# Pacing Pool's sort rows by TensorE's steps in a two-layer graph transformer

## What was changed

48 of the bias rows are issued in the second half of the features, three per step of TensorE; then one per step of `scored`, five per four steps of `scored2`, two per step of the first 32 of `q_scored`. The edge rows start behind them, two per step of `q_scored`: 7 chunks in place of 16. The other 25 chunks are issued in the edge attention, 12 rows per step, where the power of tile t-2 now stands behind the fourth row of step t. The number of rows and their contents stay.

```diff
-EARLY_CHUNKS = 16
+EARLY_CHUNKS = 7
...
+        FIRST_ROWS = 48
+
+        def scatter_bias(c):
+            POOL.indirect_dma_start(
+                out=sorted_bias, out_offset=bass.IndirectOffsetOnAxis(ap=place[:, 0, c:c + 1], axis=0),
+                in_=rec0[:, c, :], in_offset=None).then_inc(*sc_bias.up(16))
...
-            for c in range(EC):
+            for c in range(FIRST_ROWS):
                 if c % 8 == 0:
                     POOL.wait_ge(*added.at(c // 8 + 1))
-                POOL.indirect_dma_start(
-                    out=sorted_bias, out_offset=bass.IndirectOffsetOnAxis(ap=place[:, 0, c:c + 1], axis=0),
-                    in_=rec0[:, c, :], in_offset=None).then_inc(*sc_bias.up(16))
+                if c % 3 == 0:
+                    POOL.wait_ge(*fed.at(17 + c // 3))
+                scatter_bias(c)
...
                 for c in range(i * CH, (i + 1) * CH):
+                    ahead(c - first * CH)
                     POOL.indirect_dma_start(
                         out=sorted_edge, out_offset=bass.IndirectOffsetOnAxis(ap=place[:, 1, c:c + 1], axis=0),
                         in_=rec1[:, c % RB, :], in_offset=None).then_inc(*sc_edge[i % CB].up(16))
-                if between is not None:
-                    between(i - first)
 
         def pool():
+            POOL.wait_ge(*added.at(NF))
+            at = FIRST_ROWS
+            for n in range(NP):
+                POOL.wait_ge(*scored.at(n + 1))
+                scatter_bias(at + n)
+            at += NP
+            for k in range(NP + NP // 4):
+                POOL.wait_ge(*scored2.at(k * 4 // 5 + 1))
+                scatter_bias(at + k)
+            at += NP + NP // 4
+            for k in range(EC - at):
+                if k % 2 == 0:
+                    POOL.wait_ge(*q_scored.at(k // 2 + 1))
+                scatter_bias(at + k)
+            steps = (EC - at) // 2
             POOL.wait_ge(*sc_bias.now())
             POOL.wait_ge(*blank_edge.now())
             POOL.wait_ge(*places.at(2))
-            scatter_edges(rec1, 0, EARLY_CHUNKS, sc_edge, attr_in, extra_in)
+
+            def ahead(n):
+                if n % 2 == 0:
+                    POOL.wait_ge(*q_scored.at(steps + n // 2 + 1))
+
+            scatter_edges(rec1, 0, EARLY_CHUNKS, sc_edge, attr_in, extra_in, ahead)
...
-                def between(i):
-                    if i >= 2:
-                        power(i - 2)
-
-                scatter_edges(rec1, EARLY_CHUNKS, CHUNKS, sc_edge, attr_in, extra_in, between)
-                for t in range(CHUNKS - EARLY_CHUNKS - 2, NT):
+                ROWS = 12
+
+                def ahead(n):
+                    t = n // ROWS
+                    if n % ROWS == 0 and t < NT:
+                        POOL.wait_ge(*scored.at(t + 1))
+                    if n % ROWS == 4 and t >= 2:
+                        power(t - 2)
+
+                scatter_edges(rec1, EARLY_CHUNKS, CHUNKS, sc_edge, attr_in, extra_in, ahead)
+                for t in range(((CHUNKS - EARLY_CHUNKS) * CH - 5) // ROWS - 1, NT):
                     power(t)
```

More of the change, by code:

```diff
@@ L633, in program, with scatter_edges @@
         NP = NT * 4
-        def scatter_edges(rec1, first, last, sc_edge, attr_in, extra_in, between=None):
+        def scatter_edges(rec1, first, last, sc_edge, attr_in, extra_in, ahead):
             attr = I["edge_attr_64"].rearrange("(p c) w -> p c w", p=P)
```

## The program it belongs to

```python
xn = _layernorm(x, axis=-1)
x = x + _L0_gnn_ref(xn, batch0, edge_index, edge_attr_16, ...)      # attention in 32 graphs, edge bias added to scores
      + _L0_mix_ref(xn[None], ...)                                  # linear attention by random features (8 heads, m = 266)
x = x + _L0_ffn_ref(_layernorm(x, axis=-1)[None], ...)
xn = _layernorm(x, axis=-1)
x = x + _L1_gnn_ref(xn, edge_attr_64, edge_index, ...)              # messages of 32768 edges, summed by dst
...
# _L0_gnn_ref
attn = jnp.einsum('bnhd,bmhd->bnmh', q, k) * scale
eb = edge_attr @ We + be
attn = attn.at[b_idx, loc_src, loc_dst].add(eb)
attn = jax.nn.softmax(attn, axis=2)
# _L0_mix_ref
qp = softmax_kernel(q, proj, is_query=True)
kp = softmax_kernel(k, proj, is_query=False)
out = linear_attention(qp, kp, v)
# _L1_gnn_ref
msg = jax.nn.relu(x[src] + edge_attr @ W_e + b_e)
aggr = jax.ops.segment_sum(msg, dst, num_segments=x.shape[0])
```

## Baseline

| | |
|---|---|
| time, median of 3 | 3446.1 us (3444.02 to 3459.24) |
| profiled execution, its time | 3435.27 us |
| its span, mean granted clock of TensorE | 3433.4 us, 0.949 |
| PE busy | 3068.1 us (89%) |
| DVE busy | 1703.5 us (50%) |
| POOL busy | 1487.6 us (43%) |
| ACT busy | 1034.6 us (30%) |
| bias rows, L454, 256 | 260.7 us busy, mean 1018 ns |
| edge rows in the random-feature attention, L655, 128 | 123.7 us busy, mean 966 ns |
| edge rows in the edge attention, L655, 128 | 127.6 us busy, mean 997 ns |

### Its profile

How to read it: one execution, slowest core, us unless ns; L and a number is a source line. 1 busy time by engine, 2 the same in 40 slices (tenths; PEclk the granted TensorE clock), 3 DMA queues, 4 the chain that set the end, 5 groups by cost and what they waited for, 6 DMA issues and landing times.

```text
span 3433.4 us, 46441 instructions
## 1 busy us (share of the span) xinstructions
PE 3068.1 (89%) x16511; PEld 1749.4 (51%) x16511; DVE 1703.5 (50%) x3897; ACT 1034.6 (30%) x2211; POOL 1487.6 (43%) x1477
## 2 busy tenths in 40 slices
PE   6999999888999797799999996999899999999436
PEld 4543566576677443367777663444433333444222
DVE  6623355587344332566777523442277777322532
ACT  2212422396222222233443331220044444321100
POOL 0477777587755266322232104542165665000011
PEclk9999999899999898899999998999999999999658
DMA  4320012200111334244443345210276666200015
GB/s 161 130 69 7 7 53 73 93 17 21 47 47 48 105 149 176 73 114 113 110 113 104 113 121 201 80 46 1 53 242 199 192 194 175 68 25 14 11 65 172
DMA packets 252695, 326.36 MB, mean 95 GB/s; under 512 B 131535, under 2 KB 163665, under 8 KB 251956
## 3 DMA queue, kind: packets, MB, share of 16 engines
q1 hardware_dynamic: 186052, 175.41, 16.4%
q0 software_dynamic: 52736, 138.06, 13.2%
q10 hardware_dynamic: 13680, 9.93, 0.9%
HBM read 217.01 MB, written 106.96 MB: 94 GB/s over the span
## 4 chain that ended last, share of the span: by engine, by line
PE 77%; DVE 10%; issue 4%; ACT 3%; DMA 2%; POOL 2%; ACTq 1%; SPq 0%; DVEq 0%; POOLq 0%
PE bank L2454 7%; PE bank L1422 5%; PE bank L2446 4%; PE bank L671 3%; PE bank L487 3%; PE bank L1208 3%; PE bank L2155 3%; PE bank L2589 3%; PE bank L2582 3%; PE bank L1049 3%; DVE delta_tmp L1967 2%; PE bank L692 2%; PE bank L723 2%; PE bank L1842 2%; PE bank L2137 2%
## 5 line engine op out<-in xcount | busy, mean ns | idle before, releaser
L2423 POOL DMA_INDIRECT conv_src<-xn_rows,conv_rec x288 | 273.2, 949 | 303.1 <-DMA conv_rec<-sorted_edge 128.6
L454 POOL DMA_INDIRECT sorted_bias<-perf_rec,place x256 | 260.7, 1018 | 160.3 <-issue 83.1
L2454 PE MATMUL bank<-conv_msg,conv_hot 128*128 128x512 f32 x576 | 271.9, 594 | 0.7 <-ACT conv_msg L2471 0.7
L1762 POOL TENSOR_TENSOR delta_dec<-delta_dec,delta_gt 128x512 f32<-128x512 f32 x64 | 67.5, 1054 | 385.8 <-ACT delta_dec L1804 385.8
L2490 DVE TENSOR_TENSOR conv_msg<-bank,conv_src 128x512 f32<-128x512 f32 x288 | 185.5, 686 | 46.8 <-PE bank L2446 40.5
L2471 ACT ACTIVATE conv_msg<-conv_msg 128x1024 f32<-128x1024 f32 x144 | 152.2, 1057 | 101.1 <-DVE conv_msg L2490 101.1
L1049 PE MATMUL bank<-bias_prod,bias_hot 128*128 128x256 f32 x640 | 148.6, 388 | 29.1 <-issue 11.7
L2446 PE MATMUL bank<-conv_we,conv_eT 64*128 64x512 f32 x576 | 164.5, 648 | 3.1 <-ACT conv_eT L2468 3.1
L1033 POOL TENSOR_TENSOR bias_prod<-bias_col,bias_rec 128x512 f32<-128x512 f32 x128 | 147.3, 1179 | 19.6 <-PE bank L1049 19.0
L1049 PEld LDWEIGHTS bank<-bias_prod,bias_hot 128*128 128x128 f32 x640 | 121.2, 193 | 56.9 <-issue 31.4
L655 POOL DMA_INDIRECT sorted_edge<-rec,place x128 | 127.6, 997 | 38.4 <-issue 36.7
(11 more groups left out here) (473 smaller groups left out, 6607.5 us busy)
## 6 DMA issues: line engine op xcount, KB each, us to landing
delta_qk<-slot_qkv SPq DMA_DIRECT2D x32, 512.0 KB, 4.1
delta_kv<-slot_qkv SPq DMA_DIRECT2D x32, 512.0 KB, 3.8
sorted_edge<-sort_pad SPq DMA_DIRECT2D x8, 1440.0 KB, 7.1
conv_rec<-sorted_edge SPq DMA_DIRECT2D x18, 640.0 KB, 5.6
slot_out<-delta_o SPq DMA_DIRECT2D x64, 128.0 KB, 1.7
conv_src<-xn_rows,conv_rec POOLq DMA_INDIRECT x288, 3.6
X<-in_x SPq DMA_DIRECT2D x4, 1024.0 KB, 10.4
sorted_bias<-perf_rec,place POOLq DMA_INDIRECT x256, 2.1
```

What stands on the lines that cost most here:

```text
L454: POOL.indirect_dma_start(out=sorted_bias, out_offset=bass.IndirectOffsetOnAxis(ap=place[:, 0, c:c + 1], axis=0), in_=rec0[:, c, :], in_of ...
L2423: POOL.indirect_dma_start(out=src[:, n % 4, j, :], out_offset=None, in_=xn_rows, in_offset=bass.IndirectOffsetOnAxis(ap=rec[:, g % 3, k + ...
L2454: a = PE.matmul(bank[n % 2][:, :], hot[:, g % 2, k + j, :], msg[:, q, j, :], start=j == 0, stop=j == 1)
```

## Timing with the edit

New time over old: 1.003, so close to no change.

The changed kernel takes 3461.9 us (median of 42 runs, 3445.27 to 3472.86) against 3448.65 us (median of 42, 3435.4 to 3461.88): 13.2 us more, a ratio of 1.003 with an interval of 1.002 to 1.004, which is 7 to 14 us.

What follows compares the result with a forecast made beforehand. TensorE was taken to bound the stages where sort rows are issued, so pacing gives 0 to 3 us; the edge attention's tail hangs on Pool's late powers. Sum: 10 us later, 3446 + 10 = 3456 us, range 3442 to 3470.

Steps and rivals of the forecast that it cites:

- The pacing gives nothing, 0 to 3 us: Stages issuing sort rows before the edge attention: TensorE sets the time, so pacing and 72 fewer rows give 0 to 3 us.
- A step of the edge attention has room for 12 stores: Edge attention, 18.4 us step: old group 12.0 us, four more rows 5.1, half a load about 0.7, making 17.8; just fits.
- 0 to 2 us was allowed: Edge attention: powers land some 10 us into the step, the normalized tile is wanted at 13.6; perhaps 0 to 2 us lost.
- The tail follows Pool's queue: Edge attention's end: Pool's 25 chunks and 16 powers, from 874 us, end near 1168 us without waits; tile 14's power is late.
- the allowance beside it: Edge attention's tail: tile 14's power comes some 7 us late, or up to 16 if Pool has idled before.
- the 11.4 of the sum: Edge attention: Pool's assumed time per chunk, about 11.4 us, for 25 chunks beside 16 powers.
- the 7 that applied: Edge attention's tail: lateness of tile 14's power, some 7 us, without Pool having idled before.
- the 10 of the sum: Whole kernel: forecast total of 10 us later, 3446 + 10 = 3456 us.
- TensorE following Pool's pace in every step: Edge attention: powers late every step, about 2 us lost in each of 16, 3478 us; slower by over 0.5%: 0.25.
- The extra stores as a load on the other engines: Experiments' rival, edge attention: 72 extra rows slow other engines; stage stays 8 to 12 us longer; no chance given.
- the forecast's way to a faster kernel: Dense rows slow TensorE, hidden by busy time; 1% of 450 us gives 3442 us; faster by over 0.5%: 0.08.
- One step that was added for the experiments: Edge attention, powers eight rows earlier: last powers about 10 us earlier, stage 3 to 7 us over 294, kernel about 3454.

## Looking back

### Why the prediction was right

Measured: 13.2 us more over 42 runs each (3461.9 against 3448.65 us), forecast 10. Cause: in the edge attention, 16 steps of one tile of 128 nodes each, Pool now issues 200 indirect stores of the edge sort instead of 128. Its queue never runs dry, and the inverse roots of the last tiles' variances (below: roots), which Pool computes too, stand behind the stores. TensorE waits 4.57 and 5.51 us for the normalized tiles 13 and 14, waits that the kernel before hasn't; its output projections behind those waits take 5.81 and 4.53 us instead of 4.81 and 3.70. That is 10.1 + 1.8 = 11.9 of the 12.0 us by which the stage grew (314.6 us against 302.6, from its first score to the next stage's first matmul).

1. *The pacing gives nothing, 0 to 3 us.* Right, as far as the noise tells. With the pacing alone (and 72 stores of the edge attention left out, so that it keeps its old load and order) the kernel took 3447.99 us against 3451.17, a ratio of 1.0004 (0.9987 to 1.0021). With the new edge attention alone, the sorts ahead of it unpaced, it took 11.1 us more (1.001 to 1.005), and its stage 314.5 us, as in the changed kernel. Nobody waited for the early stores, and TensorE was as busy beside the burst (178.2 of 180 us in the queries) as beside the spread ones (178.4), so spreading them had nothing to earn.

2. *A step of the edge attention has room for 12 stores.* Right. A step lasts 18.4 us, and Pool's work was put at 17.8. From the first score to the sixteenth it takes 265.8 us before and after. The roots come 9.3 us after their variance in a middle step, and TensorE finds its tile ready 1.2 us ahead: nothing lost, where 0 to 2 us was allowed. By the Trainium skill (TensorE: Matmul & The Clock Gate, "Architectural detail: the array is 16× 32×32, not 1× 128×128") each of GpSimd's cores works through its queue strictly first in, first out. The trace agrees: the root of that step has its variance at 953.0 us and starts at 962.4, when the stores ahead of it are issued.

3. *The tail follows Pool's queue, which ends near 1168 us on the old clock, so the stage ends about 10 us late, 7 to 16.* Right in mechanism, short in one term, and helped by the allowance beside it. The last store's issue ended at 1182.66 us in the changed kernel; its stage began 8.6 us later than in the kernel before, so that is 1174.1 on the old clock. The term that was too small is Pool's cost of a root. A chunk (a load and 8 stores) without a root takes 11.2 us, less than the 11.4 of the sum; one with a root takes 12.2, so a root costs 1.0 us and not 0.57: beside its 0.58 us the two stores behind it mostly took about 1.3 and 1.15 us instead of 0.96. And the first chunk took 14.7 us with its loads and a wait for their data. Together 25 chunks and 15 roots took 299.9 us, where the sum had 294. The forecast put the root of tile 14 some 7 us late if Pool never idles, and up to 16 if it does. Pool did not idle, and the root came 12.0 us later than before on the old clock (1168.2 us against 1156.2), which is what the stage grew by. So the 7 that applied was 5 us short, and the 10 of the sum is near the measured growth partly by luck, since it allowed for idling that did not occur. The root of tile 13 was late as well, which the forecast did not name.

4. *The rivals.* TensorE following Pool's pace in every step, 2 us each, did not happen: the part up to the sixteenth score kept its 265.8 us. The extra stores as a load on the other engines did not either: with all 200 stores and Pool's inverse root replaced by a reciprocal on VectorE, the part from the first score to TensorE's last matmul took 293.4 us, the old length (293.6). Of the stage's growth 3.2 us remained there, since the engines meet at the stage's end and Pool was the last to come. The paced order had a share in that: it held Pool for 6.4 us in that run. Nor was there a sign that the dense stream of stores had slowed TensorE unseen, the forecast's way to a faster kernel: the pacing alone changed the time by less than the noise.

One step that was added for the experiments failed: that the roots come in time if they stand earlier in the queue. With each root eight stores earlier the stage took 317.4 us, 2.8 us longer than in the changed kernel, because Pool then waited 10.5 us for variances, all stores ended later, and the last root stood behind the last store. What TensorE waits for is the sum of Pool's work and idling up to the root that it needs next. Whether the last roots could be put ahead of the stores that are left, and the loss saved so, no run shows.

What stays open: the two profiled executions differ by 32.1 us, not by 13.2, and 12.0 of that are the edge attention. Another 8.6 us come before it, where one stretch of 20 us was granted 0.50 of the clock. One of two unpaced kernels showed it, and two of four paced ones, so it comes and goes without the pacing. The other 11.5 us lie behind the edge attention. From the first feed-forward matmul to the end six executions took 2255.3 (before), 2266.8 (changed), 2263.7, 2251.7, 2256.6 and 2266.3 us. The three longer ones are those with the long edge attention, but this can't be the rule: the change would then cost some 23 us, and the interval is 7 to 14. A part of it is the clock again. From 1675 to 1685 us the changed kernel was granted 0.54 with TensorE busy throughout, and 0.78 in the next 10 us; the kernel before had 1.00 at the same matmuls, and TensorE fell back by another 5.9 us there. Why the clock falls in one execution and not in another is open. The stage's 12.0 us agree with 13.2 by the medians and 10.3 by the means; what is left over is smaller than the noise.

### What to carry to other kernels

Before moving filler work on an in-order engine into a stage, add up that engine's whole queue in the new stage, with the short operations that others wait for. Where it ends later than the stage did, the stage's tail pays, even if every step in the middle has room; and the last steps, which are shorter, are the place to look. Moving the short operation forward in a full queue can turn its lateness into idle time of the queue, as it did here (10.5 us, and the stage 2.8 us longer). Taking work out of the queue, or giving the short operation to another engine, brought TensorE's part of the stage back to its old length. Waits that pace an engine which is always behind are inert (0.6 us here), until the engine gets lighter: then they hold it (6.4 us). And pacing stores that no one waits for bought nothing.

### What the runs showed of the hardware

An indirect store behind a small elementwise operation on GpSimd can be dearer. Behind the root at 1160.59 us of the changed kernel the first two took 1.32 and 1.15 us, the third 0.96. Where Pool had stood idle ahead of the root, as at 943.38 us with the roots eight stores earlier, the first took 1.03 us. Why, no run shows.

At the turn from keys to queries in the random-feature attention the same work can get either clock. TensorE stands still there for 2.33 and 0.65 us, and behind that the granted clock is 0.91 over the 20 us from 440 to 460 us in three executions and 0.50 in the other three (0.81 or 0.82 in the next 20 us), although TensorE is busy for 19.4 of those 20 us. The changed kernel comes to the turn 1.0 us ahead of the kernel before and leaves it 9.4 us behind: the same four matmuls start at 478.2 us against 468.8. That is 10.4 us. The timeline of the changed kernel, with the same operation at the low and at the full clock:

```profile
439.74 0.46 PE L763 MATMUL bank<-C,mix_ctx_t 66*128 66x66 f32 x4 [2.33 <-DVE mix_ctx_t L901]
...
449.22 1.97 PE L796 MATMUL bank<-mix_cx,perf_tK 128*128 128x66 f32 x8
...
467.62 1.11 PE L796 MATMUL bank<-mix_cx,perf_tK 128*128 128x66 f32 x8
```

In the kernel before the same eight matmuls take 1.11 us from 445.79 us on, behind the same idle times. The Trainium skill (TensorE: Matmul & The Clock Gate, "What's actually happening") names two states, 1.2 and 2.4 GHz; the 0.50 here is the lower. It adds that the point at which matmuls come to the full clock varies from run to run. The traces agree, and show it by as much as 20 us: the kernel before and the one with the new edge attention alone issue the same instructions up to there, and one got 0.91 and the other 0.50.
